# Score levels 2 to 5 of an RWKV block load 62, 60, 56 and 48 weight columns in place of 64

## The edit

The number of key columns that are loaded as weights was 64 for levels 1 to 5 and 32 for level 6. It is now 64 less `half`. At level 6 that is 32 as before; at levels 2, 3, 4 and 5 it is 62, 60, 56 and 48. The last `half` keys of a block are in the second run of its last pair, so no query of that level takes them. The score rows of PSUM that belong to them are now not written at that level. Level 1 is worked by the branch above and is not touched.

```diff
                             odd = rr[b][p, k, t].rearrange("p (n two h) -> p n two h", two=2, h=half)[:, :, 1, :]
-                            rows = half if j == LEVELS else HH
+                            rows = HH - half
                             ins = pe.matmul(a[q * HH:q * HH + rows, g * HH // 2:(g + 1) * HH // 2].rearrange("p (n h) -> p n h", h=half),
                                             kk[b][p, k, t.start:t.start + rows], odd, start=True, stop=True)
```

## The computation

```python
def step(state, inp):
    rt, kt, vt, wt = inp
    kv = kt[..., :, None] * vt[..., None, :]
    out = jnp.einsum('bhk,bhkv->bhv', rt, state + u[None, :, :, None] * kv)
    return (state * wt[..., None] + kv, out)
```

## The kernel as it stood

| | |
|---|---|
| time, median of 3 runs | 2990.78 us (2988.1 to 2991.21) |
| profiled execution | span 2992.0 us |
| TensorE matmul busy | 2776.9 us (93%) |
| TensorE weight load busy | 2213.3 us (74%), overlaps the matmuls |
| VectorE busy | 2361.1 us (79%) |
| ScalarE busy | 1382.2 us (46%) |
| GpSimd busy | 1284.1 us (43%) |

### One profiled run, no edit

The page is one execution under the profiler, slowest core; times in us unless marked ns, Lnnn a source line. Parts: engine busy times, 40 slices in busy tenths (PEclk is TensorE's granted clock), DMA queues, the critical chain, the costliest instruction groups (busy, mean ns, idle before and its releaser), DMA issues.

```text
span 2992.0 us, 79123 instructions
## 1 busy us (share of the span) xinstructions
PE 2776.9 (93%) x32963; PEld 2213.3 (74%) x32963; DVE 2361.1 (79%) x5345; ACT 1382.2 (46%) x2771; POOL 1284.1 (43%) x1457
## 2 busy tenths in 40 slices
PE   5789999999999999999999999999999999999876
PEld 4567777777777777777777777777777777777654
DVE  5766888888888888888888888888888888888664
ACT  1344444544454455455445545545554444554331
POOL 3344444445444444444444444444444444444320
PEclk8899999999999999999999999999999999999998
DMA  4000000000000000000000000000000000000000
GB/s 149 14 5 9 12 12 5 9 13 12 12 12 12 5 9 12 12 12 12 12 6 12 9 12 12 12 12 9 9 9 12 12 12 12 5 9 12 9 8 7
DMA packets 36832, 41.52 MB, mean 14 GB/s; under 512 B 3272, under 2 KB 35200, under 8 KB 36480
## 3 DMA queue, kind: packets, MB, share of 16 engines
q1 hardware_dynamic: 35696, 36.32, 3.8%
q10 hardware_dynamic: 784, 0.16, 0.0%
HBM read 28.08 MB, written 8.39 MB: 12 GB/s over the span
## 4 chain that ended last, share of the span: by engine, by line
PE 61%; DVE 22%; ACT 8%; issue 5%; POOL 3%; ACTq 0%; DVEq 0%; DMA 0%; POOLq 0%
PE ps_all L1456 10%; PE ps_all L1268 10%; PE ps_all L1276 7%; PE ps_all L1470 6%; PE ps_all L1507 5%; PE ps_all L1489 5%; PE ps_all L1374 4%; DVE sxrk L1130 3%; DVE att L1136 2%; PE ps_all L1260 2%; DVE stats L1028 2%; ACT mixin L916 2%; DVE chan L1074 2%; PE ps_all L1400 1%; PE ps_all L1306 1%
## 5 line engine op out<-in xcount | busy, mean ns | idle before, releaser
L758 POOL TENSOR_TENSOR mixin<-mixin,hT_tm 128x512 f32<-128x512 f32 x320 | 390.4, 1230 | 356.3 <-DVE mixin L1095 356.0
L1456 PE MATMUL ps_all<-chan,cwk 128*128 128x256 f32 x1536 | 374.4, 390 | 8.3 <-DVE chan L1074 5.4
L1130 DVE TENSOR_TENSOR sxrk<-sxrk,dec 128x512 f32<-128x512 f32 x384 | 274.2, 714 | 96.5 <-PE ps_all L1374 93.4
L1470 PE MATMUL ps_all<-cwv,chan 128*128 128x256 f32 x1536 | 344.1, 381 | 0.0
L1456 PEld LDWEIGHTS ps_all<-chan,cwk 128*128 128x128 f32 x1536 | 283.0, 191 | 63.1 <-issue 20.3
L1470 PEld LDWEIGHTS ps_all<-cwv,chan 128*128 128x128 f32 x1536 | 290.7, 191 | 38.8 <-ACT chan L858 0.3
L738 POOL TENSOR_TENSOR rstd<-var,powc 128x2 f32<-128x2 f32 x224 | 188.3, 841 | 240.9 <-DVE var L1034 239.9
L1095 DVE SCALAR_TENSOR_TENSOR mixin<-ps_all,vcol,sxrk 128x256 f32<-128x256 f32 x640 | 270.1, 475 | 24.0 <-PE ps_all L1306 10.7
L1374 PEld LDWEIGHTS ps_all<-sxrk 64*64 64x64 f32 x10240 | 168.3, 129 | 135.0 <-issue 134.8
L777 POOL TENSOR_TENSOR lora<-S,dec 128x256 f32<-128x256 f32 x128 | 91.1, 711 | 351.4 <-DVE S L1145 350.8
L1374 PE MATMUL ps_all<-sxrk 64*64 64x32 f32 x10240 | 200.9, 216 | 41.3 <-DVE att L1136 38.1
(11 more groups left out here) (185 smaller groups left out, 6305.0 us busy)
## 6 DMA issues: line engine op xcount, KB each, us to landing
xin<-in_L_attn_x_dram SPq DMA_DIRECT2D x32, 256.0 KB, 2.7
tok<-in_L_attn_x_dram SPq DMA_DIRECT2D x32, 256.0 KB, 2.8
out_dram<-x SPq DMA_DIRECT2D x32, 256.0 KB, 2.1
cwk<-in_L_attn_cWk_dram SPq DMA_DIRECT2D x2, 768.0 KB, 8.0
cwv<-in_L_attn_cWv_dram SPq DMA_DIRECT2D x2, 768.0 KB, 10.1
ffn_work<-in_L_wmod_dram SPq DMA_DIRECT2D x2, 512.0 KB, 5.2
tok<-in_L_ffn_w_down_dram SPq DMA_DIRECT2D x1, 704.0 KB, 4.2
tok<-in_L_ffn_w_gate_dram SPq DMA_DIRECT2D x1, 640.0 KB, 8.8
```

The source lines that it names most:

```text
L758: pool.tensor_tensor(m, m, hT["tm", l][:, :, :, 1:P + 1].rearrange("p k c t -> p (k c) t"), ALU.add).then_inc(ev["mixed"][b], 1)
L1130: v.tensor_tensor(rko, rko, t, ALU.mult).then_inc(ev["rk_lev"][b], 1)
L1456: ins = pe.matmul(bank(b, "ck", lj, "k")[:, m * TT:(m + 1) * TT], cwk[:, l, k, n:n + P], k_in[:, k, :], start=(k == 0), stop=(k == KC - 1))
L1470: ins = pe.matmul(bank(b, "cv", l, "v")[:, c * D:(c + 1) * D], relu[t // 2][:, t % 2, c * P:(c + 1) * P], cwv[:, l, t, :], start=(t == 0), ...
```

## A guess before measuring

The prediction took the kernel to be bound mostly by TensorE (busy 93% of the span, 61% of the chain). Of 13 us less TensorE time about half, 6.5 us, would count: 2984 us, range 2977 to 2992.

## Measured

Change in run time: -0.27%.

The kernel after takes 2982.53 us (median of 8 runs, 2980.89 to 2983.24), the kernel before 2990.28 us in the runs beside it (8 runs, 2988.0 to 2992.43): 7.75 us less, ratio 0.9973 with a 95% interval of 0.9963 to 0.9983, that is 5.1 to 11.1 us. (The ratio is an estimate of its own, so it can differ in the fourth digit from that of the medians.) The profiled executions span 2979.4 and 2992.0 us. From 400 to 2800 us of both profiled executions the granted clock was 1.00, so the clock is no rival there.

The account below looks back on a forecast made before the run.

Parts of the forecast that it names:

- The cost of a column: Weight loads of line 1374: close to 0.85 ns a column, with 62 to 48 columns expected on the same line.
- The TensorE time saved: Score stages of levels 2 to 5: 30 columns over 64 rounds at 6.8 ns each, 13 us less TensorE time.
- The share on the path: Line 1374, some 120 of 201 us busy in the chain: about half of the 13 us, 6.5 us, reaches the time.
- The reason for what is lost: Elsewhere VectorE sets the pace; it waits 93.4 us for line 1374 but is then often behind its own queue.
- Blocks of 32 columns: Weight loads: only whole blocks of 32 columns count, so nothing gained, 2991 us; chance one in four.
- Slower loads of uneven width: Loads of 62, 60 columns take longer or lose overlap: 10% more on 172 us of matmuls, half on chain, 2999 us.

## Looking back

### Why the prediction came out, and what its reasons missed

The main cause of the 7.75 us: the weight loads of the score stages (62, 60, 56 and 48 columns in place of 64 at levels 2, 3, 4 and 5) got shorter by 0.84 ns a column, and the loads are what these stages are paced by. A level has 64 stages of 32 matmul records each, all of line 1374. The line lost 12.6 us of TensorE time (200.9 to 188.3 us busy), and about six tenths of that reached the time, most of it at level 5. With 16 moving columns in place of 32 at levels 2 to 5, which leaves out half of the queries, and all 64 weight columns kept, the time stayed (2990.73 against 2990.24 us). With only 32 weight columns at levels 4 and 5, which leaves out the scores of the other keys there, the kernel got 15.9 us faster; with the same at levels 2 and 3, 4.9 us.

- **The cost of a column.** The forecast drew a straight line through loads of 128, 64 and 32 columns and put 62 to 48 on it. They lie on it: 133, 132, 127 and 121 ns. The Trainium skill ("TensorE: Matmul & The Clock Gate", section "LDWEIGHTS (loading the stationary operand)") gives the columns divided by 1.2 as the time in ns, which is 0.83 ns for each. The trace agrees with that slope (0.84 ns between 64 and 32 columns), but not with the whole: by the formula a load of 64 columns takes 53 ns, and its record is 135 ns long.
- **The TensorE time saved.** Forecast 13 us, from level 6, which already loaded 32 columns, as the model of a short stage; measured 12.6 us. That level 6 differs only in its loads could be read from the rows, but not that the loads set the pace. Halving the stream without any effect on the time shows it.
- **The share on the path.** The forecast took half, from the line's place in the chain (some 120 us of 201) and a guess about VectorE's queue: 6.5 us and 2984 us. Measured were 7.75 us of 12.6, 0.62, and 2982.53 us. The interval of the times leaves 0.40 to 0.88, so half is not refuted, and neither is the chain's own 0.6. But one share for the whole line is the wrong picture. Of the 122 us that line 1374 has in the chain of the kernel before, 26.5 us are level 6, which the change does not touch; levels 2, 3, 4 and 5 have 16.6, 21.2, 19.8 and 36.7 us, each of 43 us busy (worked out by laying the chain over the stages of each level). That is 0.39, 0.49, 0.46 and 0.85. Weighted by the columns that go (2, 4, 8 and 16), it is 0.67. That half came so near is in part luck: 16 of the 30 columns are at the level with 0.85, while a cut at levels 2 and 3 alone brought 4.9 us of 27.6, 0.18.
- **The reason for what is lost.** The forecast said that VectorE is often behind its own queue. For the change itself that is not where most of the loss lies: level 5 pays nearly in full in both layers (6.5 of 6.8 us by the starts in the trace), directly in one and through VectorE and level 6 in the other. The clearest loss is one of the two level 4 stages of a step, where TensorE waits for GpSimd's line 758 right after: its stage got 0.05 us shorter and the wait 0.06 us longer. VectorE's queue shows with larger cuts at levels 2 and 3: with 32 columns at both, their own stages won 12.5 us by the starts in the trace, and 6.4 us were given back behind them, 4.1 of these where TensorE's line 1456 waits for VectorE's line 1074.
- **Blocks of 32 columns.** One chance in four went to the case that only whole blocks of 32 count. A load of 62 columns takes 133 ns and one of 64 takes 135, so there are no such blocks here.
- **Slower loads of uneven width.** This did not happen either: the matmul records of 62 and 60 columns take 221 and 219 ns, against 222 ns at 64.

What stays open is the split of the measured 7.75 us by level. The starts in the two traces give 9.9 us for the levels and the line behind level 5; the times allow 5.1 to 11.1 us (2990.28 times the bounds of the ratio), so the distribution is shown by one trace of each kernel and the total by the runs.

### What to carry to other kernels

In a stage of small matmuls, count the weight columns. Here, with 32 moving columns and 32 to 64 weight columns in f32, each weight column cost 0.84 ns in the record of a load and some 6.7 ns in a stage of 32 loads over four quadrants, while 16 moving columns fewer were worth nothing. Products that are masked away afterwards need not be computed, but two columns are little: at level 2 they won 0.36 us in the trace, less than the times can show.

Price such a cut at each place by itself, by asking what ends the next wait. A stage was worth its full gain where the next instruction of its engine, or another engine that waits for it, had nothing else to wait for, and nothing where a third engine was due at the same moment. Then look at the stages behind it, which can give the gain back. The share of a whole line in the chain is blind to this: a cut at levels 4 and 5 reached the time with 0.59 of itself, one of the same size at levels 2 and 3 with 0.18.

### What the runs showed of the hardware that was not expected

A GpSimd instruction of 128x2 elements took 0.71 us when it began 0.2 us ahead of VectorE's product of two SBUF operands (128x512, f32), and 1.26 us when the two began within 3 ns of each other; the product took 0.69 to 0.70 us in either case. Where the product began 0.11 to 0.17 us ahead, as it does 38 times in the kernel before, the GpSimd instruction took 1.08 to 1.15 us. In both of the longer cases it ended 0.57 us after the product did. So, with only 32 weight columns at level 2, a TensorE stage that ends 0.2 us earlier made an instruction on GpSimd 0.55 us longer, at 23 of the 32 steps, 12.6 us of busy time over the kernel, only because it moved the start of the VectorE instruction.

The Trainium skill ("SBUF — State Buffer", section "Who interferes with whom") says that a VectorE instruction with two SBUF inputs and a GpSimd instruction that reads SBUF contend for a shared read interface, and that the order of issue decides which of them blocks. The GpSimd side agrees: it is held when it is not ahead. The VectorE side was not seen: with GpSimd 0.2 us ahead the product took 0.69 to 0.70 us, no longer than when it began first. That the shared interface is what holds the GpSimd instruction was not tested by itself.
